# Local attention scores from a block-diagonal query tile, or from two quarter-array matmuls

## What was changed

`bdq` is replaced by `qT`, which holds the turned queries without the zeros; the memset and its semaphore go. ScalarE copies a tile's queries with one instruction on 128 partitions in place of two on 64. In a `score` step each pair of heads takes two matmuls of 64 array rows by 64 array columns, each with 128 key columns moving, into the same places of the same bank.

```diff
-xn 0, xT 0, xn 1, clear, tables 0, geo, xcopy 0, ...
+xn 0, xT 0, xn 1, tables 0, geo, xcopy 0, ...
...
-        bdq = sb("bdq", [P, 2, NP, 2, 2, WIN])
+        qT = sb("qT", [P, 2, NP, 2, WIN])
...
-                return (s_kT, a + 1) if u[2] else (s_bdq, 2 * a + 2)
+                return (s_kT, a + 1) if u[2] else (s_qT, a + 1)
...
-                elif kind == "clear":
-
-                    pool.memset(bdq[:, :, :, :, :, :], 0.0).then_inc(s_bq0, 1)
-                    pool.wait_ge(s_bq0, 1)
...
-                    act.wait_ge(s_bq0, 1)
                     if n >= 2:
                         act.wait_ge(done["score"], halves_before(n - 1))
-                    act.activation(bdq[0:64, n % 2, :, :, 0, :], src[0:64], ACT.Copy).then_inc(s_bdq, 1)
-                    act.activation(bdq[64:P, n % 2, :, :, 1, :], src[64:P], ACT.Copy).then_inc(s_bdq, 1)
+                    act.activation(qT[:, n % 2, :, :, :], src, ACT.Copy).then_inc(s_qT, 1)
...
-                    pe.wait_ge(s_bdq, 2 * n + 2)
+                    pe.wait_ge(s_qT, n + 1)
                     pe.wait_ge(s_kT, n + 1)
                     other = NTW if w else NTW - 1
                     for c in range(NP):
-                        i = mm(o[:, P * c:P * c + P].rearrange("p (b j) -> p b j", b=2),
-                               bdq[:, n % 2, c, w, :, :].rearrange("p a i -> p (a i)"),
-                               kT[:, c, i0:i0 + other + 1:other, :], False, c == NP - 1)
+
+                        for head in (slice(0, 64), slice(64, P)):
+                            i = mm(o[head, P * c:P * c + P].rearrange("p (b j) -> p b j", b=2),
+                                   qT[head, n % 2, c, w, :],
+                                   kT[head, c, i0:i0 + other + 1:other, :], False, c == NP - 1)
```

More of the change, by code:

```diff
@@ L141 @@
 ORDER = """
-xn 0, xT 0, xn 1, clear, tables 0, geo, xcopy 0, qkv 0 0, sin 0 0, qkv 0 1, sums 0, sin 0 1, xcopy 1, newton 0,
+xn 0, xT 0, xn 1, tables 0, geo, xcopy 0, qkv 0 0, sin 0 0, qkv 0 1, sums 0, sin 0 1, xcopy 1, newton 0,
 xT 1, norm 0 0, qkv 0 2, norm 0 1, log 0, mqkv 0, cos 0 0, cos 0 1, sums 1, v 0, mqkv 1, add 0 0*, newton 1,
@@ L357, in build @@
         s_rows_in = sem("stack_rows_in")
-        s_bq0 = sem("win_q_cleared")
         s_mm3 = sem("main_max_cleared")
@@ L398, in build @@
         s_ve = [sem(f"win_v_even_in{t}") for t in range(NTW)]
-        s_bdq = sem("win_qT")
+        s_qT = sem("win_qT")
         s_kT = sem("win_kT")
```

## The program it belongs to

```python
def local_attention(q, k, v):                  # q, k, v: batch, 8 heads, n, 64
    bq = q.reshape(b, h, w, WINDOW, d) * QK_SCALE
    bk, bv = (look_around(k windows), look_around(v windows))   # previous window + own: 128 keys
    sim = einsum('bhwid,bhwjd->bhwij', bq, bk)  # 64 queries x 128 keys for each head and window
    sim = where((i < j) | (i > j + WINDOW) | (j == -1), -max, sim)
    attn = softmax(sim, axis=-1)
    return einsum('bhwij,bhwjd->bhwid', attn, bv)

for l in range(2):
    q, k, v = split(shift_token(x) @ wqkv[l])
    q, k = rotary_xpos(l2norm(q) * q_scale[l], l2norm(k) * k_scale[l])
    x = x + local_attention(q, k, v) @ wo[l]
    x = x + gated MLP of layernorm(shift_token(x))
```

## Baseline

| What | Value |
|---|---|
| median of 3 runs (lowest, highest) | 139.99 us (139.41, 140.38) |
| span of the profiled execution, slowest core | 137.0 us |
| spans of the 8 cores | 133.3 to 137.0 us |
| TensorE matmul busy | 100.5 us, 73% |
| VectorE busy | 91.9 us, 67% |
| ScalarE busy | 68.0 us, 50% |
| GpSimd busy | 56.2 us, 41% |
| score matmuls `ps<-kT,bdq` | 80 records, 12.8 us busy |
| `bdq` memset on GpSimd | 1.80 us, from 6.45 us |

### One profiled run, no edit

How to read it: one execution, slowest core, us unless ns; L and a number is a source line. 1 busy time by engine, 2 the same in 40 slices (tenths; PEclk the granted TensorE clock), 3 DMA queues, 4 the chain that set the end, 5 groups by cost and what they waited for, 6 DMA issues and landing times.

```text
span 137.0 us, 2395 instructions; the slowest of 8 cores (133.3 to 137.0 us)
## 1 busy us (share of the span) xinstructions
PE 100.5 (73%) x753; PEld 72.8 (53%) x753; DVE 91.9 (67%) x196; ACT 68.0 (50%) x193; POOL 56.2 (41%) x56
## 2 busy tenths in 40 slices
PE   0179039967497300099899999997949999999993
PEld 0033024624395200088688957455428786897992
DVE  0650398999999400024999779999989779734942
ACT  3013015693839500015437239969578998646330
POOL 4543207867699200000364001884946368103200
PEclk9999856999869985556999999999986999999999
DMA  3772896244222341510000000103000001000001
GB/s 123 178 206 75 260 301 190 4 112 112 67 56 64 109 120 57 126 30 0 0 5 0 0 5 5 41 0 77 7 0 0 2 0 43 0 0 5 0 0 48
DMA packets 10339, 8.32 MB, mean 61 GB/s; under 512 B 3778, under 2 KB 8820, under 8 KB 10228
## 3 DMA queue, kind: packets, MB, share of 16 engines
q1 hardware_dynamic: 10328, 8.18, 22.5%
HBM read 6.26 MB, written 0.85 MB: 52 GB/s over the span
## 4 chain that ended last, share of the span: by engine, by line
PE 41%; DVE 25%; issue 14%; DMA 6%; ACT 5%; SPq 4%; POOL 2%; DVEq 0%; ACTq 0%
PE ps L1143 34%; DMA hsc<-in_L_attn_head_scales 6%; DVE qk L1022 6%; DVE ss L987 5%; PE ps L1231 3%; DVE qkn L1009 2%; PE ps L1204 2%; ACT pw L853 2%; DVE wmx L1042 2%; DVE ssc L989 2%; PE acc L1143 2%; SPq L644 2%; DVE mmx L1105 1%; DVE rs L572 1%; DVE xs L1097 1%
## 5 line engine op out<-in xcount | busy, mean ns | idle before, releaser
L1143 PE MATMUL ps<-Wf,xs 128*128 128x512 f32 x36 | 20.4, 675 | 2.6 <-DMA Wf<-in_L_ffn_wqkv 1.3
L572 POOL TENSOR_TENSOR rs<-qkn,rt 128x512 f32<-128x512 f32 x11 | 15.5, 1431 | 14.9 <-DVE qkn L1009 14.9
L1105 DVE TENSOR_REDUCE mmx<-ps 128x1 f32<-128x512 f32 (+2 forms) x20 | 11.6, 629 | 15.0 <-PE ps L1143 14.9
L557 POOL TENSOR_TENSOR qk<-qk,rs 128x512 f32<-128x512 f32 x11 | 16.2, 1489 | 3.3 <-DVE qk L1022 2.7
L853 ACT ACTIVATE pw<-ps,wmx 128x128 f32<-128x128 f32 x40 | 14.1, 371 | 6.9 <-DVE wmx L1042 6.9
L1143 PE MATMUL ps<-stk,stq 97*128 97x512 bf16 (+2 forms) x24 | 6.8, 339 | 12.9 <-issue 12.5
L629 POOL TENSOR_TENSOR pw<-pw,wrec 128x512 f32<-128x512 f32 x5 | 5.2, 1039 | 25.5 <-DVE wrec L1051 25.5
L1022 DVE TENSOR_TENSOR qk<-qkn,rt 128x512 f32<-128x512 f32 x12 | 14.9, 1264 | 0.0
L1143 PEld LDWEIGHTS ps<-kT,bdq 128*128 128x128 f32 x80 | 12.8, 230 | 2.8 <-ACT bdq L832 1.8
L1143 PE MATMUL ps<-kT,bdq 128*128 128x128 f32 x80 | 12.8, 313 | 1.5 <-ACT kT L772 1.5
L1143 PE MATMUL ps<-cb 128*128 128x128 bf16 (+2 forms) x58 | 13.5, 261 | 0.0
(11 more groups left out here) (117 smaller groups left out, 227.1 us busy)
## 6 DMA issues: line engine op xcount, KB each, us to landing
ve<-va SPq DMA_DIRECT2D x8, 128.0 KB, 2.5
Wf<-in_L_ffn_wqkv SPq DMA_DIRECT2D x3, 256.0 KB, 6.1
Wf<-in_L_ffn_wqkv SPq DMA_DIRECT2D x1, 768.0 KB
W<-in_L_ffn_w SPq DMA_DIRECT2D x1, 682.0 KB
Wo<-in_L_ffn_wo SPq DMA_DIRECT2D x1, 512.0 KB
rp<-in_rope SPq DMA_DIRECT2D x1, 384.0 KB, 6.5
spill<-part SPq DMA_DIRECT2D x3, 128.0 KB
stk<-spill SPq DMA_DIRECT2D x1, 384.0 KB
```

Of the source, the lines that this page charges most:

```text
L557: eng.tensor_tensor(qk[:, b, hs, :], qk[:, b, hs, :], rs[:, b, hs, :], ALU.add).then_inc(s_qk[w], 1)
L572: eng.tensor_tensor(rs[:, b, hs, :].rearrange("p h (a d) -> p h a d", a=2), qkn[:, b, hs, :].rearrange("p h (a d) -> p h a d", a=2)[:, :, ...
L1105: dve.tensor_reduce(mmx[:, hs[0]:hs[-1] + 1, I - TILE0], src, AX.X, ALU.max, negate=True)\
L1143: return pe.matmul(o, a, b, start=start, stop=stop)
```

## Expected

TensorE was taken to set the pace in seven score steps; their added 0.35 us, roughly paid for by the shorter copies, summed to about +0.2 us, forecast 140.2 us, range 138.9 to 146.2 us.

## Timing with the edit

New time over old: 1.0105, so slower.

| | before | after |
|---|---|---|
| median (lowest, highest), 14 runs each | 139.31 us (137.73, 140.56) | 140.40 us (139.47, 142.02) |
| ratio, 95% interval | | 1.0105 (1.0066 to 1.0144) |
| profiled span, slowest core | 137.0 us | 138.5 us |
| spans of the 8 cores | 133.3 to 137.0 us | 132.7 to 138.5 us |
| score matmuls on TensorE | 80 records, 12.8 us busy | 160 records, 11.6 us busy |

The kernel became slower by 1.05%, a small slowdown clear of the noise: the medians differ by 1.09 us, and the ratio gives about 1.5 us (0.0105 x 139.3 us). The two differ because the medians take in all runs and the ratio only the fast ones, which leaves out runs with one die at a lower clock or with a time over 1.5% above the fastest. ScalarE lost the 3.6 us of copies, and the score matmuls are even busy for less, yet the end is later.

The account below looks back on a forecast made before the run.

Parts of the forecast that it names:

- two quarters of a pair overlap: Score steps: quarter matmuls of two heads run almost fully together, as value halves do, so a step stays at 0.89 us.
- serial case: Quarters sharing one accumulator bank run one after another: 1.78 us a step, 6.2 us added, about 146.2 us; slower-by-over-1% chance 0.35.
- perhaps 0.05 us for entering and leaving the smaller tiling: Cost added to each score step on TensorE for changing the array's division: 7 x 0.05 = 0.35 us.
- what moves ahead of the 12 us wait: Three score steps before TensorE's 12.47 us wait ending at 58.27 us: they can move the time neither way.
- seven steps on the path: Seven of ten score steps lie where TensorE is nearly always busy: two after the long wait, five from 104.8 us on.
- the late five: Five score steps from 104.8 us on, where TensorE is nearly always busy; 0.05 us extra was forecast for each.
- The copies: One of two ScalarE query copies per tile removed, about 0.59 us, six in all; give back 0 to 0.3 us.

## Looking back

### Why the prediction was nearly right, and where it was not

The forecast was 140.2 us and no change beyond 1%, most likely; 140.4 us was measured, and a ratio of 1.0105 (1.0066 to 1.0144), a small slowdown clear of the noise. Whether it is within 1% or just beyond, the interval leaves open. The size of the effect was put too low: about +0.2 us forecast, +1.1 us measured by the medians and about +1.5 us by the ratio. That the time was met to 0.2 us is partly luck: the forecast started from 139.99 us, the median of three runs, where fourteen runs of the kernel before give 139.31 us.

- **Main cause.** Every score step goes from the full array to quarters and back, and TensorE pays for it. A step that stands between full-array work took 1.11 us from mask to mask and takes 1.33 us. Six of the ten steps lie where TensorE sets the time. Four of them lie behind the last wait for VectorE, and from there to the end the mean time went from 31.32 to 32.17 us, 0.21 us a step. With the quarter matmuls put alone into the kernel before it was 32.17 us too. With the scores left on the full array and only the mask matmul made in quarters it was 32.46 us and the ratio 1.0133 (1.0072 to 1.0194). In the changed kernel the first score matmul comes 0.09 us later behind the mask, the 16 quarter records take 0.05 us more behind a full-array matmul than behind quarters (1.02 against 0.97 us), and another 0.09 us when full-array work follows (0.97 against 0.88 us). The Trainium skill, in "TensorEngine Tiling (Array Packing)", Key Properties, says that changing the tiling mode drains TensorE; the trace agrees, with 0.09 us more ahead of the first matmul of the new division and 0.09 us behind the last.
- **Right: two quarters of a pair overlap.** The prediction took this from the value matmuls, which already ran in column halves at 30 ns for 64 columns. 16 quarter records took 1.02 us where 8 full ones took 0.89 us and a serial run would take 1.78 us; with mask and scores both in quarters they took 0.88 us. That the pair shares one accumulator bank did no harm, its halves lie on different partitions. The Trainium skill, in "TensorEngine Tiling (Array Packing)", "Gotcha 1: PSUM Pressure", says that different row tiles cannot access one bank at the same time; the overlap measured here, on disjoint partitions of one bank, differs, and the measurement decides. The feared serial case, 146.2 us, did not come.
- **The failed step: "perhaps 0.05 us for entering and leaving the smaller tiling".** That term measured 0.22 us in a step. Part of it could be read before, in the four rows of the kernel before that stand behind this list: score matmuls with a matmul of 32 array columns behind them held TensorE 0.98 us (106.43 to 107.41), those with a full-array matmul behind them 0.89 us (108.80 to 109.69). Leaving the full array already showed its 0.09 us there. For the same reason this one step grew by 0.13 us only: it had left the full array before the change too.
- **Right in kind, not tested alone: what moves ahead of the 12 us wait.** The three steps in front of it were left out of the sum. The wait was 8.9 to 12.9 us long on the eight cores before and is 8.2 to 11.5 us after, so there is room for 3 x 0.22 us in it; where it ends differs between cores by 4 us before and 6 us after, which hides so small a shift.
- **Slightly off: seven steps on the path.** The first of the late five is followed by a wait of 1.1 us for VectorE on three of the eight cores before and on six after, and its extra time goes into that wait. The slowest core, from which the prediction was read, had no such wait: its granted clock was low there, 0.86 from 100 to 112.5 us, as it was on every core on which the wait is missing. Six steps are left: 6 x 0.22 = 1.3 us, of which the traces show 0.85 us in the late part and 0.33 us, with the clock taken out, in the earlier one.
- **The copies: no gain in the traces, one ratio unexplained.** The prediction gave the shorter copies "0 to 0.3 us", because TensorE "runs on without gaps" beside a full ScalarE. There was a gap: near 100 us TensorE waits 1.85 us for ScalarE's copy of the keys. With the shorter copies this wait ends 0.14 us sooner, but the wait for VectorE behind it takes that back. The kernel with the shorter copies alone, and full-array matmuls on mixed queries, had a ratio of 0.9924 (0.9883 to 0.9965), about 1.1 us faster, and no stretch of its trace shows where that comes from once the low clock behind the long wait is taken out. With the quarter matmuls in place, keeping the long copies and the memset made no kernel slower: 1.0063 (1.0012 to 1.0113) with them, 1.0105 without.

```profile
106.43 1.05 PE L1143 MATMUL ps<-kT,bdq 128*128 128x128 f32 x8
107.41 0.75 PE L1143 MATMUL acc<-pm,mv 128*32 128x320 f32 x8
...
108.80 1.05 PE L1143 MATMUL ps<-kT,bdq 128*128 128x128 f32 x8
109.69 0.38 PE L1143 MATMUL ps<-cb 128*128 128x512 bf16 x1
```

### What to carry to other kernels

When small matmuls are put on parts of the array, count how often the instruction stream changes the division, not only how many columns move: each way there and back cost about 0.2 us here (0.3 us where only the mask was in quarters), as much as one full-array float32 pair matmul of 128 columns. Parts of the array can pay where they shorten the matmuls, as in the value product, whose halves take 30 ns a record of 64 columns where about 55 ns would be expected one after another, or where many steps in the same division stand together; no run here measures such a gain. The zeros of the block diagonal cost TensorE nothing: with the same moving columns 8 full-array records took 0.89 us and 16 quarter records, among quarters, 0.88 us.

### What the runs showed of the hardware

- Two float32 64x64 matmuls on opposite quarters of the array, into the same bank on different partitions, run at the same time: 16 records of 128 columns in 0.88 us, 55 ns each, where full-array ones take 111 ns each.
- Going from the full array to quarter scores cost 0.09 us ahead of the first matmul and 0.05 us behind it, and going back 0.09 us. With only the mask in quarters entering cost 0.09 us and going back to full-array scores about 0.2 us. Changing from the full array to 32 columns cost 0.09 us.
- Behind a matmul of the same division the weights of the score matmuls began to load 0.03 us after the mask had started, behind one of the other division 0.31 us after.
- On the full array, cutting one bfloat16 matmul of 512 columns into four of 128 between float32 pairs cost 0.22 us a step though no more columns moved, and the kernel 1.24% (0.93 to 1.55%). This I had not expected.
